# Filter mathematics in 40 equal units over 14 groups, another column order, and earlier preparation of the first eight heads

## What was changed

It has three parts. The filter mathematics is cut into 40 units (per chunk: the factors, two blocks G, two blocks E), three of them in each group from 1 to 14; a unit's last part runs where the next unit begins. The columns of a group are ordered by head and then element, where before each half of four elements had all heads together; adapter products now address one half as runs of four columns with gaps of four, and a piece of x1 in the scratch tensor that one head quad reads is 1 KB long, where it was two pieces of 512 bytes. The heads 0 to 7 take the first 15 groups from loads made during the last group (before: heads 0 to 3) and the last group from `x1_sb`; for heads 0 and 1 its first seven slots are split before the last tile is done.

```diff
-    x1_d = nc.dram_tensor("x1_scratch", [2 * n_groups, P, heads * NT * GH], F32, kind="Internal").ap()
+    x1_d = nc.dram_tensor("x1_scratch", [n_groups, P, heads * NT * G], F32, kind="Internal").ap()
...
+    EARLY = 2 * HQ
...
+    def half_cols(t, half):
+        return t.rearrange("p (h a b) -> p a h b", a=2, b=GH)[:, half, :, :]
...
-    def factors_group(c):
-        return 3 * (c // 2) + 1 + c % 2
-    FILTERS_DONE = factors_group(n_chunks - 1) + 1
+    UNITS, PER_GROUP = 5, 3
+    def group_of_slot(j):
+        return 1 + j // PER_GROUP
+    def taps_group(c):
+        return group_of_slot(UNITS * c + 1) + 1
+    FILTERS_DONE = group_of_slot(UNITS * n_chunks)
...
                 if g == n_groups - 1:
                     sp.wait_ge(c_x1, NT * g)
                     sp.wait_ge(st_x1, 16 * g)
-                    load_u(0, 0, g)
+                    for q in range(EARLY // HQ):
+                        load_u(q, 0, g)
                 sp.wait_ge(c_x1, NT * (g + 1))
+                if g == LAST:
+                    load_filters(1)
...
-            load_u(1)
             load_u(2)
...
+            def split_u_mid(h):
+                act.wait_ge(c_x1, NT * LAST + NT - 1)
+                copy(u_last(u_hi, h, 0, NT - 1), x1_source(h, 0, NT - 1)).then_inc(c_uhi_mid, 1)
+
             def split_u_late(h):
                 act.wait_ge(c_x1, NT * n_groups)
-                copy(u_part(u_hi, h, LAST, n_groups), x1_source(h)).then_inc(c_uhi, 1)
+                s0 = NT - 1 if h < 2 else 0
+                copy(u_last(u_hi, h, s0, NT), x1_source(h, s0, NT)).then_inc(c_uhi, 1)
...
                 take_state(h, 0)
-                if ahead:
+                if h == 0:
+                    residual_late(0)
+                elif h == 1:
+                    for r in range(2, 4):
+                        residual_early(r)
+                        residual_late(r)
+                elif h < EARLY - 2:
+                    residual_early(h + 2)
+                    residual_late(h + 2)
+                elif ahead:
                     residual(h + 2)
...
             def filter_steps(g, t):
-                j, r = divmod(g - 1, 3)
-                c = 2 * j
...
-                elif r == 1:
-                    if t == 1:
-                        e_args(c, 0)
-                    elif t == 2:
-                        filter_evac(c)
-                        e_blocks(c, 0)
-                        e_args(c, 1)
-                    elif t == 3:
-                        e_blocks(c, 1)
-                        factor_args(c + 1)
-                    elif t == 4:
-                        factors_of(c + 1)
...
+                if 1 <= t <= PER_GROUP:
+                    j = PER_GROUP * (g - 1) + t - 1
+                    if 1 <= j <= UNITS * n_chunks:
+                        finish_unit(*divmod(j - 1, UNITS))
+                    if j < UNITS * n_chunks:
+                        begin_unit(*divmod(j, UNITS))
+                elif t == PER_GROUP + 1:
+                    for c in range(n_chunks):
+                        if g == taps_group(c):
+                            filter_evac(c)
...
-                    cols = slice(half * NH, (half + 1) * NH)
-                            mm = pe.matmul(acc[:, H_BANK + g % 2, cols],
-                                           a_st[:, t, half, :, :].rearrange("p k r -> p (k r)"), m[:, t, cols],
+                            mm = pe.matmul(half_cols(acc[:, H_BANK + g % 2, :], half),
+                                           a_st[:, t, half, :, :].rearrange("p k r -> p (k r)"),
+                                           half_cols(m[:, t, :], half),
...
                 for t in range(lag, NT):
+                    if g == LAST and t == NT - 1:
+                        adapters_up(g, t - lag)
+                        base(g, t)
+                        continue
                     base(g, t)
                     adapters_up(g, t - lag)
...
             def states(h):
                 pe.wait_ge(c_flo, h + 1)
-                pe.wait_ge(c_ulo, u_low_done(h))
+                pe.wait_ge(c_ulo, 3 + h if h < 2 else u_low_done(h))
                 if h < 2:
-                    pe.wait_ge(c_x1, NT * n_groups)
+                    pe.wait_ge(c_x1, NT * LAST + NT - 1 + h)
```

More of the change, by code:

```diff
@@ L38, in lora_s4d_kernel @@
     N = heads * G
-    NH = N // 2
     R2 = GH * rank
@@ L121, in lora_s4d_kernel @@
     WQ_BYTES = HQ * BLOCKS * P * 4
-    cursor[0] = max(cursor[0], fg_at + 2 * WQ_BYTES + OUT_BUFS // 2 * OUT_BYTES)
+    U_BYTES = NT * N * 4
+    OUT_EARLY = 2
+    cursor[0] = max(cursor[0], fg_at + WQ_BYTES + U_BYTES + OUT_EARLY * OUT_BYTES)
     w_at = cursor[0]
@@ L131, in lora_s4d_kernel @@
     x_lo = place("x_lo", [P, NT, N], F32R)
-    x1_sb = place("x1_sb", [P, 2, heads, NT, GH], F32)
+    x1_sb = place("x1_sb", [P, heads, NT, G], F32)
     a_raw = place("a_raw", [P, G, NT, rank], F32)
@@ L136, in lora_s4d_kernel @@
     b_st = place("b_st", [P, 2, NT, P], F32R)
-    own = place("own", [R2, 2, heads, GH], BF16)
+    own = place("own", [R2, heads, 2, GH], BF16)
     h_low = place("h_low", [R2, N], F32)
@@ L148, in lora_s4d_kernel @@
     W_TILE = NT * P * 4
[L149 to L153, removed]
-    U_BUFS = 3
-    u_raw.append(place("u_raw2", u_shape, F32, at=x_split_at))
-    out_sb += [place(f"out_sb{i}", [P, NT, batch], F32, at=x_split_at + NT * N * 4 + (i - OUT_BUFS // 2) * OUT_BYTES)
-               for i in range(OUT_BUFS // 2, OUT_BUFS)]
+    u_shape = [P, n_groups, HQ, NT, G]
+    U_BUFS = 3
+    EARLY = 2 * HQ
+    cursor[0] = fg_at
+    wq_raw = [place("wq_raw0", [P, HQ, BLOCKS, P], F32)]
+    u_raw = [place("u_raw0", u_shape, F32, at=x_raw_at), place("u_raw1", u_shape, F32)]
+    out_sb = [place(f"out_sb{i}", [P, NT, batch], F32) for i in range(OUT_EARLY)]
+    cursor[0] = x_raw_at + U_BYTES
+    wq_raw.append(place("wq_raw1", [P, HQ, BLOCKS, P], F32))
+    out_sb.append(place(f"out_sb{OUT_EARLY}", [P, NT, batch], F32))
+    assert cursor[0] <= x_split_at
+    cursor[0] = x_split_at
+    u_raw.append(place("u_raw2", u_shape, F32))
+    out_sb += [place(f"out_sb{i}", [P, NT, batch], F32) for i in range(OUT_EARLY + 1, OUT_BUFS)]
     SET_TILES = 4
@@ L208, in lora_s4d_kernel @@
     c_w0hi, c_w0lo = sem("c_w0hi"), sem("c_w0lo")
-    c_uhi_early = sem("c_uhi_early")
+    c_uhi_early, c_uhi_mid = sem("c_uhi_early"), sem("c_uhi_mid")
     c_sraw, c_x1c = sem("c_sraw"), sem("c_x1c")
@@ L258, in u_part, with x1_source, u_last @@
     def u_part(parts, h, g0, g1):
-        return parts[h % SETS][:, :, g0 * G:g1 * G].rearrange("p t (g b) -> p t g b", b=GH)
+        return parts[h % SETS][:, :, g0 * G:g1 * G].rearrange("p t (g b) -> p t g b", b=G)
     def out_part(h, g0, g1):
-        return out_sb[h % OUT_BUFS][:, :, g0 * G:g1 * G].rearrange("p t (g b) -> p t g b", b=GH)
+        return out_sb[h % OUT_BUFS][:, :, g0 * G:g1 * G].rearrange("p t (g b) -> p t g b", b=G)
     def u_source(h, g0, g1):
-        return u_raw[h // HQ % U_BUFS][:, 2 * g0:2 * g1, h % HQ, :, :].rearrange("p g t b -> p t g b")
-    def x1_source(h):
-        return x1_sb[:, :, h, :, :].rearrange("p a t b -> p t a b")
+        return u_raw[h // HQ % U_BUFS][:, g0:g1, h % HQ, :, :].rearrange("p g t b -> p t g b")
+    def x1_source(h, s0=0, s1=NT):
+        return x1_sb[:, h, s0:s1, :].unsqueeze(2)
+    def u_last(parts, h, s0, s1):
+        return parts[h % SETS][:, s0:s1, LAST * G:].rearrange("p t (g b) -> p t g b", b=G)
+    def half_cols(t, half):
+        return t.rearrange("p (h a b) -> p a h b", a=2, b=GH)[:, half, :, :]
     def u_loaded(q):
@@ L276, in u_low_done @@
     def u_low_done(h):
-        return h + 3 if h < 2 else h + 1 + min(h + 1, HQ)
+        return h + 5 if h < 2 else 6 + 2 * (min(h, EARLY - 1) - 1) + max(0, h - EARLY + 1)
     def filter_source(h):
@@ L294, in lora_s4d_kernel @@
     F_STEPS = 3
-    def factors_group(c):
-        return 3 * (c // 2) + 1 + c % 2
-    FILTERS_DONE = factors_group(n_chunks - 1) + 1
-    assert FILTERS_DONE < n_groups - 2
+    UNITS, PER_GROUP = 5, 3
[4 more added lines that the diff above has]
+    FILTERS_DONE = group_of_slot(UNITS * n_chunks)
+    assert FILTERS_DONE < n_groups - 1
     with nc.Block() as block:
@@ L378, in filter_stores @@
             def filter_stores(g):
-                j, r = divmod(g - 1, 3)
-                c = 2 * j
-                if r == 0:
-                    store_g(c, 0)
-                    store_g(c, 1)
-                elif r == 1:
[L385 to L396, removed]
+                for t in range(PER_GROUP):
+                    c, kind = divmod(PER_GROUP * (g - 1) + t - 1, UNITS)
+                    if c < 0 or c >= n_chunks:
+                        continue
+                    if kind in (1, 2):
+                        store_g(c, kind - 1)
+                    elif kind >= 3:
+                        store_e(c, kind - 3)
+                    if kind == UNITS - 1 and c + 1 < n_chunks:
+                        load_zb(c + 1)
```

(149 more changed lines are left out.)

5 lines of the change are left out of this document (2 added, 3 removed).

## What the kernel has to compute

```python
def reference(x, ids, lengths, W, bias, A_w, B_w, log_dt, C, log_A_real, A_imag, D):
    # x: (128 batch, 64 heads, 1024), float32
    A, Bw = A_w[ids], B_w[ids]                       # one adapter of 32 per batch element
    h = einsum('bsd,brd->bsr', x, A)
    x = x + einsum('bsd,od->bso', x, W) + bias + einsum('bsr,bor->bso', h, Bw)

    dt = exp(log_dt)
    dtA = (-exp(log_A_real) + 1j * A_imag) * dt[:, None]
    Ct = (C[..., 0] + 1j * C[..., 1]) * (exp(dtA) - 1.0) / (-exp(log_A_real) + 1j * A_imag)
    K = 2.0 * einsum('hn,hnl->hl', Ct, exp(dtA[:, :, None] * arange(1024))).real
    y = causal_convolution(x, K) + x * D[:, None]    # by FFT of twice the length
    return x + y * (arange(1024) < lengths[:, None])[:, None, :]
```

## The kernel as it stood

| What | Before |
|---|---|
| median of three runs | 1166.92 us |
| the profiled execution's own time | 1168.45 us |
| its span | 1166.6 us |
| TensorE busy | 1138.5 us, 98% |
| VectorE busy | 719.8 us, 62% |
| ScalarE busy | 529.9 us, 45% |
| granted TensorE clock, mean | 0.994 |
| products of the adapters, down (L1145) | 512 of 256 columns |
| products of the adapters, up (L1176) | 512 of 256 columns |

### Profiler output for the unedited kernel

How to read it: one execution, slowest core, us unless ns; L and a number is a source line. 1 busy time by engine, 2 the same in 40 slices (tenths; PEclk the granted TensorE clock), 3 DMA queues, 4 the chain that set the end, 5 groups by cost and what they waited for, 6 DMA issues and landing times.

```text
span 1166.6 us, 15767 instructions
## 1 busy us (share of the span) xinstructions
PE 1138.5 (98%) x5824; PEld 980.6 (84%) x5824; DVE 719.8 (62%) x1102; ACT 529.9 (45%) x878; POOL 31.1 (3%) x78
## 2 busy tenths in 40 slices
PE   7999999999999999999999999999979999999998
PEld 6788888888888888888888888888869889988897
DVE  5757475656566573756656573414148888888786
ACT  5233250523524322515126151203158888888885
POOL 1000000000000000000000000000000000100000
PEclk9999999999999999999999999999979999999999
DMA  6693526445252625346262618324078999999983
GB/s 191 179 123 114 181 58 207 131 129 189 65 181 66 206 86 149 110 144 198 61 193 55 199 55 289 134 47 140 1 238 283 317 296 309 304 310 305 298 281 126
DMA packets 160256, 202.59 MB, mean 174 GB/s; under 512 B 17267, under 2 KB 131892, under 8 KB 154164
## 3 DMA queue, kind: packets, MB, share of 16 engines
q1 hardware_dynamic: 160180, 201.59, 57.1%
HBM read 117.54 MB, written 84.02 MB: 173 GB/s over the span
## 4 chain that ended last, share of the span: by engine, by line
PE 67%; DVE 13%; DMA 10%; ACT 6%; issue 3%; SPq 1%; DVEq 0%; ACTq 0%
PE acc L1163 41%; PE acc L1211 16%; DMA out<-out_sb 7%; PE acc L1145 5%; PE acc L1176 3%; PE acc L1234 2%; ACT L553 2%; ACT L566 1%; DVE x_sb L747 1%; DMA state_scratch<-g_sb 1%; DVE e_sb L945 1%; DVE e_sb L943 1%; DVE eg_s L939 1%; DVE a_st L702 1%; DVE g_sb L923 1%
## 5 line engine op out<-in xcount | busy, mean ns | idle before, releaser
L1163 PE MATMUL acc<-x_hi,w_hi 128*128 128x512 f32 x1024 | 402.7, 393 | 15.8 <-DVE x_lo L702 13.7
L1163 PE MATMUL acc<-x_lo,w_hi 128*128 128x512 f32 x1024 | 400.4, 391 | 0.0
L1163 PE MATMUL acc<-x_hi,w_lo 128*128 128x512 f32 x1024 | 399.1, 390 | 0.0
L1163 PEld LDWEIGHTS acc<-x_hi,w_hi 128*128 128x128 f32 x1024 | 193.0, 188 | 55.3 <-issue 15.2
L747 DVE SCALAR_TENSOR_TENSOR x_sb<-acc,bias_sb,x_raw 128x512 f32<-128x512 f32 x128 | 94.3, 748 | 222.6 <-PE acc L1176 212.2
L1163 PEld LDWEIGHTS acc<-x_hi,w_lo 128*128 128x128 f32 x1024 | 192.7, 188 | 41.2
L1163 PEld LDWEIGHTS acc<-x_lo,w_hi 128*128 128x128 f32 x1024 | 193.2, 189 | 35.4
L1211 PE MATMUL acc<-u_hi,f_hi 128*128 128x512 f32 (+1 forms) x320 | 132.0, 413 | 3.6 <-DVE u_lo L702 3.6
L502 ACT ACTIVATE x_hi<-x_raw 128x512 fp32r<-128x512 f32 x128 | 77.4, 628 | 122.4 <-PE acc L1163 116.1
L1211 PE MATMUL acc<-u_hi,f_lo 128*128 128x512 f32 (+1 forms) x320 | 121.2, 379 | 0.0
L1211 PE MATMUL acc<-u_lo,f_hi 128*128 128x512 f32 (+1 forms) x320 | 119.8, 374 | 0.0
(11 more groups left out here) (155 smaller groups left out, 1418.3 us busy)
## 6 DMA issues: line engine op xcount, KB each, us to landing
x_scratch<-x_sb SPq DMA_DIRECT2D x16, 2048.0 KB, 7.4
out<-out_sb SPq DMA_DIRECT2D x63, 512.0 KB, 6.0
x_raw<-x_t SPq DMA_DIRECT2D x15, 2048.0 KB, 12.6
u_raw<-x_scratch SPq DMA_DIRECT2D x15, 2048.0 KB, 14.5
wq_raw<-state_scratch SPq DMA_DIRECT2D x16, 1024.0 KB, 8.1
a_raw<-lora_a SPq DMA_DIRECT2D x128, 64.0 KB, 4.3
b_raw<-lora_b SPq DMA_DIRECT2D x128, 64.0 KB, 4.3
state_scratch<-g_sb SPq DMA_DIRECT2D x16, 512.0 KB, 3.1
```

Source lines behind the costliest of these rows:

```text
L1163: mm = pe.matmul(acc[:, n % O_BANKS, :], w, m, start=k == 0 and i == 0, stop=False)
```

## On the chip

New time over old: 0.9844, so faster.

The changed kernel takes 1149.08 us (median of four runs, 1146.97 to 1150.48) against 1167.2 us for the kernel before in the same comparison. The ratio is 0.9844, with a 95% interval of 0.9816 to 0.9871: 1.6% faster, 18 us.

What follows compares the result with a forecast made beforehand. The prediction took TensorE, busy for 98% of the span, to bound the whole kernel. From 1166.9 us it subtracted 8 us for stage one and 9 us net for the passage, giving about 1149.5 us, range 1142 to 1164.

Steps and rivals of the forecast that it cites:

- Stage one: Stalls between groups, 8.9 us, from VectorE and ScalarE alternating through three or four filter units; about 8 us expected back.
- Wider packets for u help little, since TensorE bounds the heads afterwards: In the running heads: wider pieces in the loads of u would bring little; no figure was given.
- The products with gaps: Adapter products, 121 us in all, might run a quarter slower: 30 us added, 1180 us; given "some chance".
- The passage to the heads: Between last group and heads: 10.7 us lost behind a late load; loading earlier would win about 9 us net.
- ScalarE's extra copies: At the heads: split copies for heads 2 to 7, with two residuals in head 1, give back 1 to 3 us.

Runs made afterwards that it cites:

- run 2: No run: part of "The down products run 2% faster", where "run" is a verb; 32 down products take 3.75 us instead of 3.83 us.

## Review

### Why the prediction came out near, with two steps of it wrong

The time was predicted as 1149.5 us and is 1149.08 us, but that the sum came out so close is luck: two errors cancelled. The cause of the result is threefold: the even filter units gave 7.7 us, the column order 5.9 us (each measured alone), and the earlier preparation of the heads 5.1 us (the changed kernel against one with only units and columns, 1154.14 us).

**Stage one: right in what would come back, its stalls a little too large.** The prediction said that the stalls between groups come from VectorE and ScalarE taking turns through too many filter units, and that 8 us would come back. With the units alone the kernel took 1159.41 us against 1167.13 us, and the distances between groups became 51.36 us or, with a filter product, 52.14 us, with no stall left: between 70 and 810 us TensorE's eight waits for the low parts of x, 5.3 us in all, were gone. The stalls were 7.1 us, not the 8.9 us that the prediction counted: a filter product costs 0.78 us, because the 24 products behind it take 5.69 instead of 5.47 us, and I had put it down at 0.56 us. That the stalls come from the schedule of the filters is shown. Whether the number of turns makes them or the amount of filter work in a group is not, as the new schedule changes both.

**"Wider packets for u help little, since TensorE bounds the heads afterwards": wrong.** This is the step that failed. TensorE's busy share of 98% hid that the transfers were full. Between 900 and 1100 us of the kernel before, the transfers' share was 0.99; ScalarE waited 17.2 us in the heads for output buffers to be stored, and TensorE stood idle for 1.6 us of the 200. With the column order alone ScalarE waited 4.5 us and the heads did 1076 products in these 200 us instead of 1057, with no idle time; with the load of u cut back to 512-byte pieces in the changed kernel they did 1054 again and the kernel took 1153.18 us, 3 to 4 us more. The count of products is the firm part: 1075 to 1077 in the three kernels with both the new order and an otherwise unaltered queue, 1054 to 1057 in the three with pieces of 512 bytes. What it is worth in the time is less sure. From the start of the last adapter products to the end the profiled executions took 364.0 us before, 359.3 us with the order alone, 361.3 us with the even filter units alone, 360.1 us with both, 359.2 us with the narrow pieces and 355.9 us in the changed kernel, so the wide pieces gave 4.7, 1.2 and 3.3 us in three pairs, passage included. The chain of waits before had 7% of the span in the stores of the output, and after it 1%, which could have been a warning; but the row does not decide it alone, as the fastest kernel of all (1141.75 us, below) has 5% there and still does 1071 products in these 200 us. The median of a load of u fell from 14.5 to 13.3 us. The Trainium skill, page "DMA: Bandwidth & Descriptors", section "Why small descriptors are slow (HBM only)", tells of a fixed overhead of about 3 cycles and 32 bytes of metadata for each packet; by its cycles alone two packets of 512 bytes would take 38 where one of 1 KB takes 35, an estimate of 9% for the bus. The trace agrees in direction and shows a larger effect. For the same bytes all transfers together took 9% less of the engines' time (a share of 0.99 at 305 GB/s against 0.91 at 309 GB/s), though only the loads of u had wider pieces, and they are little more than a third of the bytes of a head (512 KB beside a store of 512 KB and 384 KB of filters).

**The products with gaps: no loss, a small gain.** The prediction's strongest way to a slower kernel was that adapter products which read and write runs of four columns with gaps of four run a quarter slower, 30 us. The down products run 2% faster: 32 of them take 3.75 us instead of 3.83 us, in all six kernels with the new order and in neither of the two with the old. A whole group takes 51.10 us instead of 51.36 us; of these 0.26 us the down products are 0.08 us, and most of the rest stands in the dense products between them, 24 of which take 5.45 us instead of 5.47 us seven times in a group. Over fourteen distances that is 3.6 us once no stall stands beside it; with the order alone, stalls left in place, the last group's adapter products started at 800.09 us instead of 802.59 us, 2.5 us earlier. The Trainium skill, page "SBUF — State Buffer", section "Door 1: The DMA port swizzle (why `[64,N]` ≈ `[32,N]`)", says that "any non-contiguous PSUM access pattern significantly slows down matmuls"; here the output has 16 contiguous bytes and then a gap of 16, and the measurement decides against it for this pattern. Why they are faster was not tested.

**The passage to the heads: right in kind, the term too large.** The prediction counted 10.7 us lost behind the old load and expected 9 us net, with 1 to 3 us given back to ScalarE's extra copies. It gave 5.1 us. The old wait went entirely: TensorE goes from the last group's products to the first head's without a gap at 838.42 us, where it had waited 3.6 us for the low parts of u and started at 852.03 us. But a new wait of 5.3 us came at 860 us, with a clock of 0.76 and 0.90 in the two stretches of 10 us from there. It isn't ScalarE's copies. The last store of x1, the filters of two quads, two loads of u and the first stores of heads now stand in one busy queue; the store of head 0 landed after 12.42 us, and the copy for head 6 waited for its buffer. One quad of these filters was moved there by the change itself, in front of the last store of x1, which takes 11.38 us instead of 6.39 us and holds back what waits for it; what an earlier place would give was not tested. Issuing the first two stores earlier only moved the wait to a later store (3.1 us, total time 1147.74 us). With the same early stores and 2.25 MB less to load in this stretch (heads 8 to 15 with stale data), the wait fell to 0.5 us, the clock stayed at 1.00, and the kernel took 1141.75 us. So the wait that is left at the passage comes from what must be moved there. That preparing more heads early brings the demand of the running heads forward onto it is my reading, and no run shows it by itself.

The first group's adapter products start 1.1 us later in the profiled run of the changed kernel (71.24 against 70.18 us). In five of the experiments this start lies between 70.1 and 71.6 us, so nothing is drawn from it.

### What to carry to other kernels

A busy share of 98% on the engine that bounds does not say that the transfers are free. Read the window of the running stage: where the transfers' share is 0.99 and copies wait for stores, fewer and wider packets are worth time, here 2% more products in the same 200 us. When work is prepared earlier, sum the megabytes that must move in the first stretch after it, and put them against the rate the trace shows (here 305 to 312 GB/s in the running heads); a wait that is taken away with a transfer behind it can come back a few buffers later, as the store of head 0 did (5.3 us, then 3.1 us at a later store). When a sum comes out right, measure its terms alone: here two were wrong by 6 and by 4 us in opposite directions.

### What the runs showed of the hardware

- A matmul of 128 by 128 on 256 columns whose moving columns and output come in runs of four with gaps of four (16 bytes and 16 bytes) is a little faster than a contiguous one: 3.75 us for 32 against 3.83 us, in six kernels against two. Why was not tested.
- A filter product of 8 columns of weights (L1185 before) costs more than its own 0.56 us for 16 instructions: the 24 products behind it took 5.69 us instead of 5.47 us, so that each costs 0.78 us.
- A store of 512 KB, 5.5 us in the median of the changed kernel, took 12.42 and 15.37 us when issued behind a load of 2 MB in a busy queue.
- In the running heads, loads of 2 MB in pieces of 1 KB instead of 512 bytes brought the transfers' share from 0.99 at 305 GB/s to 0.91 at 309 GB/s.
- After an idle stretch of 5.3 us the granted clock was 0.76 and then 0.90 in two windows of 10 us, though TensorE was busy throughout the second.
